# Products without use at four places where TensorE stands idle, in a four-layer hybrid network

### What does this kernel compute?

```python
def coor_descent_route(x, routing_token, num_tokens):
    s = jnp.einsum('bnd,d->bn', x, routing_token)            # scores
    ...
    def step(carry, _):
        a_prev, b = carry
        a = constant - EPS * jax.nn.logsumexp((s + b) / EPS, axis=-1, keepdims=True)
        b = -jax.nn.relu(s + a)
        return ((a, b), None)
    (a, b), _ = jax.lax.scan(step, (a0, b0), None, length=N_ITERS)   # 50
    scores = jnp.exp((s + a + b) / EPS)                       # the kernel's keys
    sel_scores, sel_idx = jax.lax.top_k(scores, num_tokens)   # 256 of 512
    ...

light_out = ffn(x, gamma_light, w1_light, b1_light, w2_light, b2_light)
sel_scores, sel_idx = coor_descent_route(x, routing_token, NUM_HEAVY)
routed = x[batch_range, sel_idx]
routed_out = ffn(routed, gamma_heavy, w1_heavy, b1_heavy, w2_heavy, b2_heavy)
...
return light_out + heavy_out
```

### What was edited?

Three calls of `keep_clock` are added to the light block: 20 products in front of the scores' transposes, 22 behind them, 12 in front of the wait for the keys. The light block runs twice. At the recurrent stage's end, in front of the last batch's output, the count goes from 20 to 40. All write a bank that holds nothing needed at that time.

```diff
@@ light_phase, TensorE
+            keep_clock(nc, g, tp[0], 20)
             pe.wait_ge(r.r_scale, SCALE_STEPS * f + SCORE_STEPS)
             scores = g.score[:, :].rearrange("p (b t) -> p t b", t=T)
             for t in range(T):
                 mm = nc.tensor.transpose(st[0:B, t * P:(t + 1) * P], scores[:, t, :], g.ident[:, :])
             mm.then_inc(r.r_tp, 1)
+            keep_clock(nc, g, tp[0], 22)
             turn(0, 0)
...
                     turn(b + 1, (b + 1) % PAIR)
                     up(b, b % PAIR)
+            keep_clock(nc, g, tp[0], 12)
             pe.wait_ge(r.r_step, base + STEPS)
             for t in range(T):
                 mm = nc.tensor.transpose(kc[:, t * B:(t + 1) * B], kept.key[:, t * P:(t + 1) * P], g.ident[0:B, 0:B])
@@ hawk_phase, TensorE
                 if is_last(i):
-                    keep_clock(nc, g, tp[0], 20)
+                    keep_clock(nc, g, tp[0], 40)
```

### What does the profiler show before the change?

The page is one execution under the profiler, slowest core; times in us unless marked ns, Lnnn a source line. Parts: engine busy times, 40 slices in busy tenths (PEclk is TensorE's granted clock), DMA queues, the critical chain, the costliest instruction groups (busy, mean ns, idle before and its releaser), DMA issues. The chain is left out here.

```text
span 786.5 us, 13294 instructions
## 1 busy us (share of the span) xinstructions
PE 675.9 (86%) x4232; PEld 595.0 (76%) x4232; DVE 645.1 (82%) x1533; ACT 472.7 (60%) x877; POOL 361.6 (46%) x279
## 2 busy tenths in 40 slices
PE   3999999946879999988999999998964787998996
PEld 2788778835768999976777777786853676898996
DVE  5768888689876787778899999999898988588864
ACT  4554333217964644656878878977752796455552
POOL 4843443007923645533046534624440883364651
PEclk9999999967979999999999999999996799999999
DMA  9111000003330222211000000000000333023343
GB/s 334 82 60 61 0 0 0 1 0 108 107 95 28 68 78 83 68 44 64 1 1 1 0 2 0 0 0 1 1 0 0 109 107 102 28 68 116 125 134 128
DMA packets 27985, 43.40 MB, mean 55 GB/s; under 512 B 2256, under 2 KB 22736, under 8 KB 27296
## 3 DMA queue, kind: packets, MB, share of 16 engines
q1 hardware_dynamic: 24816, 34.64, 12.9%
q0 software_dynamic: 2976, 8.13, 3.2%
q10 hardware_dynamic: 144, 0.02, 0.0%
HBM read 26.23 MB, written 16.55 MB: 54 GB/s over the span
## 5 line engine op out<-in xcount | busy, mean ns | idle before, releaser
L1337 ACT ACTIVATE h_gh<-h_hid,g_vec 128x256 fp32r<-128x256 f32 x128 | 62.2, 486 | 66.9 <-PE h_hid L87 66.6
L1918 POOL TENSOR_TENSOR h_si<-h_si,h_xc 128x512 f32<-128x512 f32 x21 | 36.3, 1753 | 96.6 <-ACT h_si L1702 96.6
L1394 DVE TENSOR_TENSOR h_gl<-h_hid,h_gh 128x512 fp32r<-128x512 f32 x64 | 43.9, 687 | 44.5 <-ACT h_hid L1338 42.0
L979 DVE SCALAR_TENSOR_TENSOR k_ind<-l_exp,l_u,l_kth 8x512 f32<-8x512 f32 x100 | 73.9, 739 | 4.7 <-ACT l_exp L929 1.2
L87 PE MATMUL h_acc<-g_w_h,h_gh 128*128 128x256 f32 x256 | 72.8, 285 | 3.8 <-DVE h_gl L1394 3.8
L87 PE MATMUL h_hid<-h_yg_h,g_w_h 128*128 128x256 f32 x256 | 74.6, 291 | 1.0 <-DVE h_yg_l L1386 1.0
L87 PE MATMUL h_acc<-g_w_l,h_gh 128*128 128x256 f32 x256 | 72.7, 284 | 0.0
L87 PE MATMUL h_acc<-g_w_h,h_gl 128*128 128x256 f32 x256 | 72.5, 283 | 0.0
L87 PE MATMUL h_hid<-h_yg_h,g_w_l 128*128 128x256 f32 x256 | 72.1, 282 | 0.0
L87 PE MATMUL h_hid<-h_yg_l,g_w_h 128*128 128x256 f32 x256 | 72.0, 281 | 0.0
L1154 POOL DMA_INDIRECT k_y<-tokens,k_to_gather x32 | 35.1, 1096 | 71.3 <-issue 40.9
(11 more groups left out here) (352 smaller groups left out, 2305.6 us busy)
## 6 DMA issues: line engine op xcount, KB each, us to landing
tokens<-k_y SPq DMA_DIRECT2D x16, 512.0 KB, 2.8
k_keys<-tokens SPq DMA_DIRECT2D x13, 512.0 KB, 3.9
k_keys<-key_rows SPq DMA_DIRECT2D x14, 256.0 KB, 4.4
out<-g_x SPq DMA_DIRECT2D x7, 512.0 KB, 3.6
g_x<-in_x SPq DMA_DIRECT2D x2, 1536.0 KB, 12.1
raw_ff<-in_w SPq DMA_DIRECT2D x2, 1152.0 KB, 17.2
raw_ff<-in_gw SPq DMA_DIRECT2D x1, 1152.0 KB, 5.2
g_x<-in_x SPq DMA_DIRECT2D x2, 512.0 KB, 5.4
```

Of the source, the lines that this page charges most:

```text
L979: nc.vector.scalar_tensor_tensor(junk, exps, u, w.kth[:, 0:1].broadcast_to([B, N]), ALU.min, ALU.mult, accum_out=w.u[:, (j + 1) % 2:(j + 1 ...
L1337: nc.scalar.activation(w.gh[:, p, u % 2, :], whole, ACT.Gelu, bias=g.b1[:, u:u + 1])
L1394: nc.vector.tensor_tensor(w.gl[:, p, :, :], hid[p][:, :].rearrange("p (u s) -> p u s", u=2), w.gh[:, p, :, :].bitcast(F32), ALU.subtract). ...
L1918: nc.gpsimd.tensor_tensor(w.si[:, j, :], w.si[:, j, :], w.xc[:, par, j, :], ALU.mult).then_inc(s.h_m1, 1)
```

### How long did it take before?

| | |
|---|---|
| median of three runs | 790.42 us (787.47 to 795.13) |
| profiled execution, its own time | 788.31 us |
| span of the profile | 786.5 us |
| TensorE busy | 675.9 us (86%) |
| VectorE busy | 645.1 us (82%) |
| ScalarE busy | 472.7 us (60%) |
| GpSimd busy | 361.6 us (46%) |
| granted TensorE clock, mean | 0.954 |
| granted clock by slice of 19.7 us, in tenths | 9999999967979999999999999999996799999999 |

### What happened to the run time?

Slower: a run takes 1.6% more time than it did.

| | before | after |
|---|---|---|
| median of six runs | 790.02 us (785.86 to 795.13) | 800.27 us (797.56 to 804.01) |
| ratio to before | | 1.0156 (95%: 1.0127 to 1.0185) |
| profiled execution | 788.31 us, span 786.5 | 801.48 us, span 799.7 |
| granted TensorE clock, mean | 0.954 | 0.976 |

The account below looks back on a forecast made before the run. Not TensorE bounds the three places: VectorE does at the recurrent stage's end, and in front of the scores the order, a block beginning for all engines together. 790.4 + 8.8 - 1.2 = 798, rounded down to 797.5 us, range 792 to 803.

Parts of the forecast that it names:

- The main cause: In front of the scores: 20 products begin only with the block and last 7.1 us; both light stages together +8.8 us.
- The recurrent stage's end: 20 further products fill 4.70 us of idle time; output products run some 2.5 us sooner, VectorE gives back 0 us.
- The keys: 12 products before the keys' transposes; in the first light stage a kept clock shortens these and the ranks': -1.2 us.
- Light products earlier: Light networks in the light blocks: earlier products, for which the sum of 798 was rounded down to 797.5 us.

### Why was the prediction right in its main step, and where it missed?

**The main cause, foreseen.** The kernel is slower (ratio 1.0156) because 20 products without use stand in TensorE's program in front of the scores' transposes, which routing waits for, and can't begin in the idle time that was meant for them. A block begins for all engines together; TensorE's idle 6.78 us lay mostly ahead of that moment, and only 2.1 us behind it. The products began with the block (610.59 us, GpSimd at 610.55) at a clock that had fallen, lasted 7.48 us in the first light block and 6.50 us in the second, and the first routing step came 4.82 and 3.83 us later than before. The forecast was 7.1 us of products and 4.4 us of delay for each light block, 8.8 together; the traces show 8.65. That the sum is this near is in part luck, as one block came out above the forecast and the other below. With this part alone the kernel took 798.14 us against 788.81 (ratio 1.0109, or 8.6 us); with this part alone taken out of the change it took 788.6 us (ratio 0.9982); with 4 products in its place, which last 2.05 us, it took 789.46 us (ratio 0.9996). Length beyond the free time costs, a product in front as such does not.

**The recurrent stage's end gives nothing: right.** The forecast was that 20 more products there let the last batch's output products run at the full clock, and that no time comes of it, since VectorE is busy throughout. The output products did, in about 4.5 us instead of 7.2, but VectorE works through its residuals and moments without a gap: from its first residual of that stretch to the next block's start 11.91 us before and 11.92 after. This place was read from the traces and not tried alone.

**The keys: right direction, mis-sized.** The forecast was a gain of 1.2 us in the first light block, from shorter transposes of the keys and of the ranks. The transposes of the keys did get shorter (1.11 to 0.65 us), but from the keys to the first gather's row numbers it was 9.11 us before and 8.39 after, a gain of 0.72. A VectorE operation on 4 columns took 1.20 us instead of 0.16. It ended at 240.56, when two operations of GpSimd, begun back to back at 238.03 and 2.50 us long, ended as well. Before, with TensorE slower, those two had a gap between them, and the VectorE operation fell into it. The VectorE operation behind it started 1.26 us after the ranks' transposes began, and at the next such place, with no such hold-up, 0.74 us after; so by these rows the hold-up took about 0.5 us (an estimate), which is what the gain lacks. In all twelve light blocks of the six traces the VectorE operation took 1.18 to 1.20 us where GpSimd's two operations ran back to back (eight blocks, one of them the second block of the kernel before), and 0.16 us where they had a gap (four). That GpSimd held it up is read from this agreement; no run was made to try it.

**Light products earlier: wrong.** The forecast took half a microsecond off for a light network that starts at the full clock. But the network is paced by the engines that feed it: it began 2.13 us behind the first routing step before and after, when ScalarE had its first rows ready, and after that TensorE, quicker, only waited longer for GpSimd (1.61 and 2.09 us instead of 0.57 and 1.07). In the first light block its clock then fell in the midst of a batch, a Gelu came 1.53 us late, and ScalarE, in program order, gave VectorE the routing's logarithm 1.55 us later. The first routing took 47.46 us instead of 45.92. So this step gave a loss of 1.5 us in one block and nothing in the other, where a gain was forecast.

**What stays open.** The whole change costs 1.56%; its front part alone 1.09%, against another set of runs of the kernel before, and the other three together nothing that can be measured. The two intervals overlap (1.0127 to 1.0185, and 1.0077 to 1.0142), so the rest of about 0.5% may be chance. Four pieces of the profile's 13.2 us lie outside the scores:

- 2.23 us ahead of the first light block, where no changed instruction has run yet. Two of the six traces reach that block at 172.8 to 173.0 us and four at 174.9 to 175.2, and two of these four are of kernels as fast as before.
- 1.54 us in the first routing, by the late Gelu. Four light blocks have products both in front of and behind the scores' transposes, two with 20 in front and two with 4. In three of these four the clock fell at this place and routing took 47.4 to 47.5 us; in the eight light blocks with products at one of the two places or at neither, this happened in none. So the late Gelu goes with the change, though not every time. With 4 products in front both routings took 1.5 us more, and the ratio was 0.9996; its interval, up to 1.0032, leaves room for 2.5 us.
- 1.36 us at the end of the second light block, where TensorE was through with its light products sooner, stood idle for 2.17 us, and ran the 8 useless products of the kernel before at the low clock, 3.34 us instead of 2.10, with the next block waiting for their end. Without the 20 products in front the same 8 took 3.31 us in the first light block, and that kernel was no slower (ratio 0.9982).
- 1.41 us in the second heavy block, whose code does not differ. There TensorE waited 1.94 us for a gather, and its granted clock over 720 to 740 us was 0.91; before, it waited 2.33 us at the same place, and the clock over 708 to 728 us was 1.00.

Whether the last two falls of the clock belong to the change or to the execution is not settled.

### What carries over to other kernels?

Idle time in a profile has a position in the program as well as a length: look at what ended it, and where the instruction that you want to put there could begin at the earliest. Filler that keeps a clock must end, at the low clock's price, before the work behind it is ready; else it is a delay on the chain. A higher mean clock (0.954 to 0.976 here) is no gain in itself: without the 20 products in front the mean was 0.972, with 4 of them 0.979, and both times were that of the kernel before.

### What did the hardware show unexpectedly?

The same idle times did not always bring the clock down. In the second light block after, TensorE waited for GpSimd just as long as in the first, and went on at the full clock:

```profile
635.09 0.39 PE L87 MATMUL l_out<-g_w_h,l_gh 128*128 128x256 f32 x1 [2.09 <-POOL l_gl L1060]
635.31 0.28 PE L87 MATMUL l_out<-g_w_l,l_gh 128*128 128x256 f32 x1
...
636.15 0.28 PE L87 MATMUL l_out<-g_w_h,l_gh 128*128 128x256 f32 x1
```

In the first block, 1.3 us behind a wait of 2.09 us, the same products took 0.41 us. With 4 products in front of the scores, the clock fell behind such waits (1.60 to 1.63 and 2.09 us) in both light blocks. So the length of one idle time did not tell here whether the clock would fall.

The VectorE operation of 1.20 us instead of 0.16 was not expected either: it reads two small tiles in SBUF and ended within 0.03 us of GpSimd's pair. It is not new with the change, as the second light block of the kernel before has it too (1.20 us at 661.95 us). In the twelve light blocks it comes just where GpSimd's two operations follow each other without a gap. The Trainium skill, "SBUF — State Buffer", section "SBUF: two separate sides", says that VectorE and GpSimd share a pair of ports, held by one of them for a whole instruction, and that a VectorE operation with two inputs in SBUF takes part in this against a GpSimd operation that reads SBUF. The 1.18 to 1.20 us in eight blocks and the 0.16 us in four fit that, though no run here took GpSimd's operations away.
